# Attention gate folded into the output matrix; query normalisation on ScalarE, mean offset on GpSimd

## The diff under test

The normalisation `xn = (X - mean) * rstd` moves from VectorE to ScalarE, as `Identity(rstd * X + mean_off)`, behind the second exponential of the step. GpSimd makes `mean_off = -mean * rstd` behind `rstd`. ScalarE multiplies the output matrix of each layer by tanh of its gate once, so the residual is a plain addition. The first projection of each layer waits for the scaled matrix.

```diff
@@ -158,7 +158,7 @@
         st6 = [sb(f"st6{i}", [P, 6]) for i in range(2)]
         mv = [sb(f"mv{i}", [P, 2]) for i in range(2)]
         veps = [sb(f"veps{i}", [P, 1]) for i in range(2)]
-        rstd = [sb(f"rstd{i}", [P, 1]) for i in range(2)]
+        rstd, mean_off = ([sb(f"{n}{i}", [P, 1]) for i in range(2)] for n in ("rstd", "mean_off"))
         lneps = sb("lneps", [P, TILES])
         st6p = sb("st6p", [P, TILES, 6])
         mvp = sb("mvp", [P, TILES, 2])
@@ -378,7 +378,7 @@
             "x_loaded0 x_loaded1 x_loaded2 first_loaded small_loaded moe_loaded peer_loaded ctx_loaded0 ctx_loaded1 w1_loaded "
             "consts_set bo_scaled bo_added iota_set wva_set tanh_set "
 
-            "stats_ready statsp_ready mv_ready mvp_ready veps_ready vepsp_ready rstd_ready rstdp_ready xn_ready x_updated "
+            "stats_ready statsp_ready mv_ready mvp_ready rstd_parts vepsp_ready rstd_ready rstdp_ready xn_ready x_updated "
 
             "pre_done xk_evac v_proj v_evac v_rest ones_set q_done q_evac kbd_ready s_done smax_ready s_shifted e_ready "
             "pt_done pt_evac pv_done rden_ready o_norm o_turned ot_evac wo_done "
@@ -533,9 +533,13 @@
 
                 g = tile + l * TILES
                 pool.wait_ge(s["mv_ready"], g.t + 1)
-                nc.gpsimd.tensor_tensor(veps[tile.par][:], mv[tile.par][:, 1:2], lneps[:, 0:1], ALU.add).then_inc(s["veps_ready"], 1)
-                pool.wait_ge(s["veps_ready"], g.t + 1)
-                nc.gpsimd.tensor_tensor(rstd[tile.par][:], veps[tile.par][:], mhalf[:, 0:1], ALU.pow).then_inc(s["rstd_ready"], 1)
+                nc.gpsimd.tensor_tensor(veps[tile.par][:], mv[tile.par][:, 1:2], lneps[:, 0:1], ALU.add).then_inc(s["rstd_parts"], 1)
+                pool.wait_ge(s["rstd_parts"], 2 * g.t + 1)
+                later(pool, s["xn_ready"], g.t - 1)
+                nc.gpsimd.tensor_tensor(rstd[tile.par][:], veps[tile.par][:], mhalf[:, 0:1], ALU.pow).then_inc(s["rstd_parts"], 1)
+                pool.wait_ge(s["rstd_parts"], 2 * g.t + 2)
+                nc.gpsimd.tensor_scalar(mean_off[tile.par][:], mv[tile.par][:, 0:1], rstd[tile.par][:], -1.0, ALU.mult, ALU.mult)\
+                    .then_inc(s["rstd_ready"], 1)
 
             def add_output_bias(t):
 
@@ -722,6 +726,14 @@
                     later(act, s["kbd_ready"], g.t - 1)
                     nc.scalar.activation(XK[tile.par][:], B6[:, 0:P + LK], ACT.Copy).then_inc(s["xk_evac"], 1)
 
+                def ln_apply(tile, l=l):
+
+                    g = tile + l * TILES
+                    act.wait_ge(s["rstd_ready"], g.t + 1)
+                    later(act, s["pre_done"], g.t - 1)
+                    nc.scalar.activation(xn[tile.par][:], X[:, tile.t, :], ACT.Identity, bias=mean_off[tile.par][:],
+                                         scale=rstd[tile.par][:]).then_inc(s["xn_ready"], 1)
+
                 def v_evac(tile, l=l):
 
                     g = tile + l * TILES
@@ -773,21 +785,31 @@
                                          PTB[b][0:rows, 0:blocks * P].rearrange("p (h n) -> p h n", h=blocks),
                                          ACT.Copy).then_inc(s["pt_evac"], 1)
 
+                ln_apply(Tile(0, 0))
+                ln_apply(Tile(0, 1))
                 xk_evac(Tile(0, 0))
                 q_evac(Tile(0, 0), 0)
                 q_evac(Tile(0, 0), 1)
                 xk_evac(Tile(0, 1))
+                ln_apply(Tile(1, 0))
                 v_evac(Tile(0, 0))
                 for b in range(NS):
                     q_evac(Tile(0, 1), b)
                     exps(Tile(0, 0), b)
 
+                def scale_output(layer):
+
+                    nc.scalar.activation(wo[layer][:], wo[layer][:], ACT.Identity, scale=tg[:, layer:layer + 1])\
+                        .then_inc(s["tanh_set"], 1)
+
                 def step(tile):
 
                     if tile.t < 4:
                         if tile.t == 0 and l == 0:
                             act.wait_ge(s["small_loaded"], 16 * N_SMALL)
                             nc.scalar.activation(tg[:], gates[:], ACT.Tanh).then_inc(s["tanh_set"], 1)
+                            act.wait_ge(s["tanh_set"], 1)
+                            scale_output(0)
                         for dst, src in moe_loads[2 * tile.t:2 * tile.t + 2] if l == 0 else ():
                             act.dma_start(dst, src).then_inc(s["moe_loaded"], 16)
                     pt_evac(tile, 0)
@@ -809,6 +831,8 @@
                         xrt_evac(tile.t - 2)
                     if has(tile + 1):
                         exps(tile + 1, 1)
+                    if has(tile + 3):
+                        ln_apply(tile + 3)
                 attn_tiles(step)
                 ot_evac(Tile(TILES // 2 - 1, 1))
 
@@ -842,6 +866,8 @@
                             x_evac(b + 2)
                         if b + 1 < BLOCKS:
                             relu_low(b + 1)
+                    act.wait_ge(s["moe_loaded"], 16 * N_MOE)
+                    scale_output(1)
 
             def sim_evac(i):
 
@@ -1003,8 +1029,8 @@
 
                     g = tile + l * TILES
                     pe.wait_ge(s["ot_evac"], g.t + 1)
-                    if l == 0 and first(tile):
-                        pe.wait_ge(s["small_loaded"], 16 * N_SMALL)
+                    if first(tile):
+                        pe.wait_ge(s["tanh_set"], 2 + l)
                     nc.tensor.matmul(WO, OTs[:], wo[l][:], start=True, stop=True).then_inc(s["wo_done"], 1)
 
                 pre(Tile(0, 0))
@@ -1310,14 +1336,6 @@
                 wait_apart(dve, s["consts_set"], s["stats_ready"], g.t + 1)
                 nc.vector.bn_aggr(mv[tile.par][:], st6[tile.par][:]).then_inc(s["mv_ready"], 1)
 
-            def ln_apply(tile, l):
-
-                g = tile + l * TILES
-                dve.wait_ge(s["rstd_ready"], g.t + 1)
-                later(dve, s["pre_done"], g.t - 1)
-                nc.vector.tensor_scalar(xn[tile.par][:], X[:, tile.t, :], mv[tile.par][:, 0:1], rstd[tile.par][:],
-                                        ALU.subtract, ALU.mult).then_inc(s["xn_ready"], 1)
-
             def late_mv(t):
 
                 wait_apart(dve, s["consts_set"], s["statsp_ready"], t + 1)
@@ -1417,8 +1435,7 @@
                     dve.wait_ge(s["wo_done"], g.t + 1)
                     if l == 0:
                         dve.wait_ge(s["bo_added"], tile.t + 1)
-                    nc.vector.scalar_tensor_tensor(out=X[:, tile.t, :], in0=WO, scalar=tg[:, l:l + 1], in1=X[:, tile.t, :],
-                                                   op0=ALU.mult, op1=ALU.add).then_inc(s["x_updated"], 1)
+                    nc.vector.tensor_tensor(X[:, tile.t, :], WO, X[:, tile.t, :], ALU.add).then_inc(s["x_updated"], 1)
 
                 def later_stats(tile):
 
@@ -1432,7 +1449,6 @@
                         combine(t, 1)
                     ln_stats(tile, l)
                     ln_mv(tile, l)
-                    ln_apply(tile, l)
                 v_rest(Tile(0, 0))
                 for b in range(NS):
                     maximum(Tile(0, 0), b)
@@ -1519,8 +1535,6 @@
                     chosen_now = groups_at(at, CHOOSE_LAG) if l == 0 else []
                     for c in chosen_now:
                         choice_numbers(c)
-                    if has(tile + 3):
-                        ln_apply(tile + 3, l)
                     for c in chosen_now:
                         choice_hots(c)
 
```

## What the kernel has to compute

```python
def _layernorm(x, axis=-1, eps=1e-05):
    m = jnp.mean(x, axis=axis, keepdims=True)
    v = jnp.var(x, axis=axis, keepdims=True)
    return (x - m) / jnp.sqrt(v + eps)
...
    # _L0_xattn_ref
    qh = (q @ Wq + bq).reshape(B, LQ, HEADS, D_K).transpose(0, 2, 1, 3)
    kh = (k @ Wk + bk).reshape(B, LKV, HEADS, D_K).transpose(0, 2, 1, 3)
    vh = (v @ Wv + bv).reshape(B, LKV, HEADS, D_K).transpose(0, 2, 1, 3)
    scores = jnp.einsum('bhqd,bhkd->bhqk', qh, kh) * scale
    attn = jax.nn.softmax(scores, axis=-1)
    out = jnp.einsum('bhqk,bhkd->bhqd', attn, vh)
    concat = out.transpose(0, 2, 1, 3).reshape(B, LQ, D_MODEL)
    return concat @ Wo + bo
...
x = x + jnp.tanh(g_xattn[0]) * _L0_xattn_ref(_layernorm(x, axis=-1), ctx_512, ctx_512, ...)
x = x + jnp.tanh(g_ffn[0]) * _L0_ffn_ref(_layernorm(x, axis=-1), ...)        # top 2 of 8 experts
x = x + jnp.tanh(g_xattn[1]) * _L1_xattn_ref(_layernorm(x, axis=-1), ctx_512, ...)
x = x + jnp.tanh(g_ffn[1]) * _L1_ffn_ref(_layernorm(x, axis=-1), ...)        # product keys
```

## The kernel as it stood

| | |
|---|---|
| time, median of 3 runs | 772.32 us (769.07 to 777.6) |
| profiled execution | 769.35 us; span of its slowest core 767.5 us |
| spans of the cores | 755.6 to 767.5 us (die 0), 727.6 to 729.9 us (die 1) |
| PE / DVE / ACT / POOL busy, whole span | 83% / 73% / 57% / 54% |
| 140 to 200 us (layer 0 attention), busy of 60 us | PE 56.25, DVE 49.28, ACT 46.19, POOL 39.60 |
| 540 to 600 us (layer 1 attention), busy of 60 us | PE 53.57, DVE 50.36, ACT 44.48, POOL 43.08 |
| granted clock in both windows | 1.00 |

### One profiled run, no edit

One profiled execution on the slowest core, in us unless ns is written; L12 is line 12 of the kernel. 1 busy time (PEld: TensorE's weight loads), 2 busy tenths in 40 slices (PEclk: granted clock), 3 DMA queues, 4 the chain that ended last, 5 costly groups with the idle time before them and its releaser, 6 DMA issues.

```text
span 767.5 us, 20602 instructions; the slowest of 8 cores (727.6 to 767.5 us)
## 1 busy us (share of the span) xinstructions
PE 640.6 (83%) x6344; PEld 556.6 (73%) x6344; DVE 562.8 (73%) x2056; ACT 439.5 (57%) x1129; POOL 412.1 (54%) x666
## 2 busy tenths in 40 slices
PE   4999999999985169999996788999898999945757
PEld 3888877777774059999996577777777777633747
DVE  2789788888873456666664678888888888469993
ACT  2888787777761024444442477767777777212333
POOL 5343766676664655555552756777777653400703
PEclk9999999999995569999999799999999999956575
DMA  3222222310100012223233222222111100000000
GB/s 86 54 62 62 64 75 56 86 26 16 21 16 5 16 43 70 71 72 72 67 71 45 53 55 56 73 65 60 29 28 28 30 23 6 1 0 1 0 1 15
DMA packets 38397, 32.31 MB, mean 42 GB/s; under 512 B 8992, under 2 KB 32291, under 8 KB 38291
## 3 DMA queue, kind: packets, MB, share of 16 engines
q1 hardware_dynamic: 30928, 21.33, 10.3%
q0 software_dynamic: 6368, 8.89, 5.8%
q10 hardware_dynamic: 995, 0.77, 0.4%
HBM read 23.79 MB, written 7.18 MB: 40 GB/s over the span
## 4 chain that ended last, share of the span: by engine, by line
PE 51%; DVE 28%; issue 11%; another core or an unknown queue 4%; ACT 3%; POOL 1%; DMA 1%; DVEq 0%; SPq 0%; ACTq 0%; POOLq 0%
PE B L1151 8%; PE S L1140 8%; PE S L953 6%; DVE E L1387 5%; DVE mx L1376 4%; PE B L992 4%; PE B L1008 4%; PE PT L970 3%; PE B L933 2%; PE B L1000 2%; DVE xn L1318 2%; DVE On L1411 2%; PE B L934 2%; DVE i L1833 1%
## 5 line engine op out<-in xcount | busy, mean ns | idle before, releaser
L953 PE MATMUL S<-Kbd,G 128*128 128x308 f32 x512 | 163.1, 442 | 2.2 <-ACT G L742 1.9
L742 ACT ACTIVATE G<-B,bq 32x128 f32<-32x128 f32 x256 | 91.9, 359 | 53.3 <-PE B L943 44.2
L1387 DVE TENSOR_TENSOR E<-S,mx 128x512 f32<-128x512 f32 (+1 forms) x256 | 108.3, 464 | 0.2
L617 POOL DMA_INDIRECT Xg<-x_rows,order x71 | 72.1, 1016 | 66.8 <-PE PT L1129 56.9
L1376 DVE TENSOR_REDUCE mx<-S 128x8 f32<-128x616 f32 x128 | 99.8, 780 | 9.7 <-PE S L953 7.0
L953 PEld LDWEIGHTS S<-Kbd,G 128*128 128x128 f32 x512 | 89.1, 194 | 23.5 <-issue 4.3
L772 ACT ACTIVATE PTs<-PT 128x512 f32<-128x512 f32 (+1 forms) x192 | 95.0, 522 | 19.0 <-PE PT L970 9.0
L750 ACT ACTIVATE E<-E 128x616 f32<-128x616 f32 x128 | 91.8, 717 | 7.6 <-DVE E L1387 2.8
L992 PE MATMUL B<-Vbd,PTs 128*64 128x18 f32 x2048 | 81.9, 211 | 5.5 <-issue 3.1
L576 POOL TENSOR_TENSOR Kbd<-XK,hmask 128x308 f32<-128x308 f32 x64 | 45.1, 704 | 73.1 <-ACT XK L723 72.7
L992 PEld LDWEIGHTS B<-Vbd,PTs 128*64 128x64 f32 x2048 | 73.1, 139 | 14.9 <-issue 8.5
(11 more groups left out here) (230 smaller groups left out, 1299.2 us busy)
## 6 DMA issues: line engine op xcount, KB each, us to landing
y_rows<-ysb SPq DMA_DIRECT2D x71, 64.0 KB
w<-in_w SPq DMA_DIRECT2D x16, 256.0 KB, 3.5
ctxT<-in_ctxT SPq DMA_DIRECT2D x64, 58.0 KB
X<-in_x SPq DMA_DIRECT2D x8, 256.0 KB, 3.9
x_rows<-shared SPq DMA_DIRECT2D x32, 64.0 KB, 4.0
Xg<-x_rows,order POOLq DMA_INDIRECT x71
id_rows<-ids,row_u POOLq DMA_INDIRECT x64
YG<-y_rows,slot_i POOLq DMA_INDIRECT x64
```

Source lines behind the costliest of these rows:

```text
L617: nc.gpsimd.indirect_dma_start(out=Xg[b % NX][:], out_offset=None, in_=x_rows, in_offset=bass.IndirectOffsetOnAxis(ap=order[:, b:b + 1], a ...
L742: cp = nc.scalar.activation(QZ[tile.par][rows, q, :], B6[rows, 0:P], ACT.Identity, bias=bq[l][rows, 0:1])
L953: mm = nc.tensor.matmul(SB[b][:, q % 2, 0:QH * LK], QZ[tile.par][:, q, :], Kbd[tile.par][:].rearrange("p h k -> p (h k)"), start=True, sto ...
L1387: sub = nc.vector.tensor_tensor(e, sc[:, :, :, k0:k1], mq[:, :, :, None].to_broadcast([P, 2, QH, k1 - k0]), ALU.subtract)
```

## Measured

Change in run time: +0.84%.

The kernel became slower. The changed kernel takes 776.61 us (median of 21 runs, 770.93 to 829.19), the kernel before 769.36 us in the same series (21 runs, 765.92 to 788.94); the ratio is 1.0084, with a 95% interval of 1.0061 to 1.0107.

What follows compares the result with a forecast made beforehand. The prediction took TensorE as nearly full (56.3 of 60 us in layer one), still waiting for VectorE's handoff of On. Gains of 6 us in layer one and 5 us in layer two made 11 us: 761 us, between 750 and 773.

Steps and rivals of the forecast that it cites:

- a third tiny operation: On GpSimd, the added mean offset: about 0.2 us, said to be done well ahead of need.
- The sum: Both attention layers: 6 us gained in layer one and 5 us in layer two, together 11 us, giving 761 us.
- The unread wait: Layer two, VectorE's reciprocal: waits 13.8 us in 16 tiles for something remote that xn may not touch.
- 5 us of gain for that layer: Layer two, TensorE's wait for On: 13.4 us in 16 tiles, counted as 0.15 us for each of 32 tiles.
- Taking xn out of VectorE's stretch ahead of On: Layer one: TensorE's waits for On, 0.39 us each, shrink by 0.2 us for each of 30 tiles, 6 us.
- The cost on ScalarE: Added 128x128 pass behind the second exponential: 0.28 to 0.36 us, mostly absorbed by 0.69 us idle before the XK eviction.
- the prediction's rival: ScalarE's delay passes through OTs and XK; each of 64 tiles loses 0.15 us: 782 us; over 1% slower given 0.08.
- The gate: VectorE's residual add loses its gate multiplication, worth 0.05 us at most; scaling the output matrix costs two short passes.

## Looking back

### Why the prediction was wrong

The forecast was 761 us, faster by 11 us; the kernel takes 776.6 us against 769.4, slower by 0.84%.

**Main cause.** mean_off, the small operation -mean * rstd that the change adds, stands on GpSimd directly ahead of the two indirect loads of each step in the second attention layer. It moved them from 0.04 to 0.40 us behind the start of TensorE's value products. On the slower die the completion signal of these products is late in any case, and comes 0.7 to 1.1 us behind the end of the second load; so it came later again, 1.7 to 2.0 us from the last product's start in the mean instead of 1.5 to 1.6. The reciprocal, the normalised output and TensorE's next turn wait for that signal. Layer 1 grew there from 213 to 216 us to 221 to 229 us. Two further kernels, run on another chip, show it. With mean_off moved behind the loads, and nothing else edited, the signal was back at 1.5 to 1.6 us, layer 1 at 213 to 216 us, and the kernel took 770.7 us, no longer told apart from the kernel before (ratio 0.999 to 1.0058). With mean_off alone added to the kernel before, the kernel took 778.2 us (ratio 1.0125).

**The step that failed.** "GpSimd gets a third tiny operation, about 0.2 us, well ahead of need." The size was near (0.26 us, and 0.36 us of delay for what follows) and mean_off was indeed ahead of its own reader. But what stands behind it on the same engine was not looked at: the loads, and through them TensorE's signals. The sum had no term for it; it cost most of the 7 to 16 us by which layer 1 grew.

**The unread wait: a second term that failed.** The prediction saw the reciprocal wait 13.8 us for something remote in layer 1, left it as a thing that xn may not touch, and still booked 5 us of gain for that layer. The wait was for TensorE's late signal, which holds the loop there whatever VectorE does. The gain was nil: with xn moved and mean_off behind the loads, layer 1 took 212.8 to 215.7 us on the slower die, and 211.0 to 215.7 us on the same die with only the gate folded and xn left on VectorE. With plain loads from SyncE in place of the indirect ones no signal was late and the layer took 198 to 199 us. A wait with an unknown releaser that sits in the loop is the term to settle first.

**Layer 0 on the slower die: right in mechanism, and near in size.** Taking xn out of VectorE's stretch ahead of On was said to give 6 us there; the layer went from 210 to 211 us to 205 to 206, and the weight loads' wait for On from 9.2 to 2.5 us. The gate alone (209 to 210 us) and mean_off alone (208 to 211 us) did not do it, so by elimination it is the moved normalisation. The move alone was not run.

**The cost on ScalarE was under-sized.** The pass was put at 0.28 to 0.36 us and called mostly absorbed. It took 0.48 us. On the faster die, where next to no signal is late, this side shows by itself: both layers grew, layer 0 from 198 to 202 us and layer 1 from 198 to 203, and both still took 202 us with mean_off moved behind the loads. This is the size of the prediction's rival, that each tile loses 0.15 us by ScalarE's delay. In layer 0 it came not by its path through OTs and XK but directly: the transpose of xn starts later behind the matmul ahead of it and the next matmul later behind it, 0.20 us more a tile on one core read in detail. In layer 1 that was 0.12 us; another 0.11 us stood between the transposes of the probabilities, whose eviction ScalarE makes right behind the new pass, and 0.10 us was gained ahead of On. On the slower die this cost is outweighed in layer 0.

**The gate** was said to be worth 0.05 us a tile at most. Alone it gave 768.1 against 770.0 us, within the noise (0.995 to 1.003).

**What stays open.** Why GpSimd's issue of indirect loads delays TensorE's signals, why on one die only, and whether the products themselves or only their signals end late. The run with plain loads shows that the lateness goes with the indirect loads, not with the bytes; it does not show the path. Nor is it settled why core 0 lost 16 us in the second layer and cores 2 and 3 only 7, or what raised that layer by 6 to 7 us on the faster die with mean_off alone.

### What to carry to other kernels

A small operation is priced by what it pushes back on its own engine, not by its own slack: look at what follows it in that engine's order, above all at DMA issues, and put it behind them if its reader can wait. Before booking a gain in a loop, settle each large wait in it whose releaser the profile calls remote: compare the semaphore's time with the end of the row that should have set it, and pair updates and rows in order, since with late signals the first update behind a row can be that of an earlier one. Moving work off a busy engine is worth what the new place allows; here xn went from 1.5 us of slack to none.

### What the runs showed of the hardware

- While GpSimd issues indirect loads or stores, the completion signals of TensorE's matmuls came late, those of the value products of layer 1 up to 2.9 us behind their rows' ends, on the four cores of one die only (die 0 on one chip, die 1 on the other); on the other die the last value product's came 0.02 to 0.05 us behind its row in the mean, and 0 to 3 signals a core in each attention layer were over 0.2 us late. With the 64 loads issued by SyncE as plain ones, none was over 0.2 us late in that stage, and the layer took 198 to 199 us on both dies instead of 221 to 229 on the slower one.
- The delay depends on where the issue falls: with the loads 0.36 us later against the value products, the signal of the last one came 1.6 to 2.0 us from its start in the mean instead of 1.45 to 1.6 us.
- A 128x128 pass from SBUF to SBUF took 0.48 us on ScalarE (64 rows of core 6, 476 to 493 ns) and 0.31 to 0.32 us on VectorE, which stretched to 0.72 us beside GpSimd's multiplication Kbd and stayed at 0.31 to 0.41 us beside an indirect load alone (core 0, kernel before).
